# A two-layer graph network with experts: projections ahead of the gates, register loads ahead of the score turn, expert rows weighted before they are stored

**Trace summary.** The page is one execution under the profiler, slowest core; times in us unless marked ns, Lnnn a source line. Parts: engine busy times, 40 slices in busy tenths (PEclk is TensorE's granted clock), DMA queues, the critical chain, the costliest instruction groups (busy, mean ns, idle before and its releaser), DMA issues. The chain is left out here.

```text
span 3295.8 us, 53313 instructions
## 1 busy us (share of the span) xinstructions
PE 2616.7 (79%) x12364; PEld 2121.9 (64%) x12365; DVE 1967.0 (60%) x4264; ACT 1294.8 (39%) x2966; POOL 1718.7 (52%) x1706
## 2 busy tenths in 40 slices
PE   4678788886888888866996558888888856899993
PEld 3556566665666666655996336666666645899993
DVE  4677677765777677665223838888888873311112
ACT  3334343433333333331332235666666444233331
POOL 0777777723777777501553037777777450122220
PEclk9676777787677777765998778888888876799996
DMA  5666666614666665405666357887887402555555
GB/s 100 162 161 155 159 154 159 157 51 128 157 154 157 156 155 153 110 23 210 211 211 176 83 174 232 235 237 230 234 238 235 133 9 95 199 176 183 185 177 153
DMA packets 210649, 532.85 MB, mean 162 GB/s; under 512 B 61684, under 2 KB 101983, under 8 KB 202393
## 3 DMA queue, kind: packets, MB, share of 16 engines
q0 software_dynamic: 95136, 281.78, 32.8%
q1 hardware_dynamic: 112761, 248.51, 24.3%
q10 hardware_dynamic: 2688, 1.82, 0.2%
HBM read 492.29 MB, written 39.68 MB: 161 GB/s over the span
## 5 line engine op out<-in xcount | busy, mean ns | idle before, releaser
L676 POOL DMA_INDIRECT e_rowbuf<-row_tab,e_idx x1422 | 1422.4, 1000 | 727.1 <-issue 327.9
L134 PE MATMUL e_p_z<-e_rowbuf,e_hot 125*126 125x264 f32 (+2 forms) x2880 | 931.3, 480 | 24.2 <-DVE e_rowbuf L944 17.6
L134 PEld LDWEIGHTS e_p_z<-e_rowbuf,e_hot 125*126 125x126 f32 x2880 | 648.6, 236 | 177.2 <-issue 40.8
L134 PE MATMUL e_p_q<-z,e_codet 125*125 x960 | 314.8, 490 | 79.5 <-issue 60.0
L749 ACT ACTIVATE e_zb<-e_p_z 30x264 f32<-30x264 f32 (+1 forms) x480 | 175.2, 379 | 511.1 <-PE e_p_z L134 508.2
L1809 ACT ACTIVATE x_ht<-x_p_h,x_pack 128x128 f32<-128x128 f32 x704 | 201.3, 368 | 434.2 <-PE x_p_h L134 434.2
L134 PEld LDWEIGHTS x_p_h<-x_xt,x_pack 128*128 128x128 f32 x2816 | 336.5, 194 | 6.0
L134 PE MATMUL x_p_h<-x_xt,x_pack 128*128 128x128 f32 x2816 | 336.9, 277 | 0.0
L1730 POOL DMA_INDIRECT y_tab<-x_yb,x_home x120 | 119.2, 994 | 394.4 <-DVE x_yb L1837 391.0
L134 PEld LDWEIGHTS e_p_q<-dwin,e_codet 125*125 125x125 f32 x1920 | 274.6, 228 | 77.9 <-issue 73.8
L134 PE MATMUL x_p_y<-x_w,x_ht 128*128 x1408 | 323.4, 379 | 0.0
(11 more groups left out here) (335 smaller groups left out, 3003.5 us busy)
## 6 DMA issues: line engine op xcount, KB each, us to landing
e_codet<-code_tab SPq DMA_DIRECT2D x144, 610.4 KB
x_pack<-in_pack SPq DMA_DIRECT2D x56, 1030.0 KB, 5.2
x_pack<-in_pack SPq DMA_DIRECT2D x64, 516.0 KB, 3.7
e_rowbuf<-row_tab,e_idx POOLq DMA_INDIRECT x1422, 5.3
x_got<-y_tab SPq DMA_DIRECT2D x20, 560.0 KB
x_w<-in_w SPq DMA_DIRECT2D x16, 512.0 KB, 9.2
x_w<-in_w SPq DMA_DIRECT2D x8, 1024.0 KB, 12.1
row_tab<-kv SPq DMA_DIRECT2D x5, 1120.0 KB
```

What stands on the lines that cost most here:

```text
L134: return nc.tensor.matmul(*args, **kw)
L676: g.indirect_dma_start(out=rowbuf[k][:, q, 0:ATT[l]["ROW"]], out_offset=None, in_=row_tab[l], in_offset=bass.IndirectOffsetOnAxis(ap=idx[k ...
```

**Starting point.**

| what | before |
|---|---|
| median of 3 runs | 3288.68 us |
| lowest and highest | 3283.74 and 3292.13 us |
| the profiled execution's own time | 3298.31 us |
| its span in the trace | 3295.8 us |
| TensorE, VectorE, GpSimd, ScalarE busy | 79%, 60%, 52%, 39% |
| granted TensorE clock, mean | 0.801 |

**Reference program.**

```python
def _layernorm(x, axis=-1, eps=1e-05):
    m = jnp.mean(x, axis=axis, keepdims=True)
    v = jnp.var(x, axis=axis, keepdims=True)
    return (x - m) / jnp.sqrt(v + eps)

def gat_layer(h, W, a_src, a_dst, src, dst, concat):
    hp = (h @ W.T).reshape(n, nh, nf)
    e = (hp[src] * a_src).sum(-1) + (hp[dst] * a_dst).sum(-1)
    e = jnp.where(e > 0, e, NEG_SLOPE * e)
    ...                                   # softmax over the edges of each dst
    out = jax.ops.segment_sum(hp[src] * alpha[..., None], dst, num_segments=n)

def _L0_ffn_ref(x, ...):                  # 16 experts, hidden 512, top 2
    topk_vals, topk_idx = jax.lax.top_k(x @ gate_w + gate_b, K)
    topk_w = jax.nn.softmax(topk_vals, axis=-1)
    ...
    moe = jnp.sum(topk_w[..., None] * sel, axis=2)
    y = x + moe
    return (y - mu) / jnp.sqrt(var + EPS) * gamma + beta

def _L1_gnn_ref(h, src, dst, W_qkv, ...): # 8 heads
    score = jnp.einsum('ehd,ehd->eh', q[dst], k[src]) * SCALE
    ...                                   # softmax over the edges of each dst
    h_new = jax.ops.segment_sum(attn[:, :, None] * v[src], dst, num_segments=n)
    h_out = jnp.transpose(h_new, (0, 2, 1)).reshape(n, DIM)
    return (h_out + h) @ W_out + b_out

def _L1_ffn_ref(x, ...):                  # 8 experts, hidden 1024, top 2 of softmax
    xn = (xt - mu) * jax.lax.rsqrt(var + LN_EPS)
    xe = xn[None, :, :] * ln_g[:, None, :] + ln_b[:, None, :]
    h = jax.nn.gelu(xe @ W1 + b1, approximate=False)     # per expert
    y = h @ W2 + b2
    out = (weights[:, :, None] * sel).sum(axis=1)

x = x + _L0_gnn_ref(_layernorm(x), ...)
x = x + _L0_ffn_ref(_layernorm(x), ...)
x = x + _L1_gnn_ref(_layernorm(x), src, dst, ...)
x = x + _L1_ffn_ref(_layernorm(x), ...)
return x
```

**Modification.** Third merge: all 25 windows are projected ahead of all gates, the first ten windows' sums of parts are added by VectorE, and GpSimd writes the normalised rows of the first ten windows. A few idle products stand at TensorE's start of each merge. Third edge pass: the five window registers are loaded ahead of the score turn, which moves from the end of a batch to the start of the next. Experts: the two weights of a row travel with it in two more columns of the gathered table, and each expert row is weighted before it is stored. The first stage then adds plain rows; the second stage writes x to a table first, and each block's scatter adds into it, one after the other; a copy from table to output ends the kernel.

```diff
+        xn_tab = [nc.dram_tensor(f"xn_tab{f}", (N, D + 2), F32).ap() for f in range(2)]
+        y_tab = nc.dram_tensor("y_tab", (2 * N + 128 * FFN[0]["NBLK"], D), F32).ap()
+        sum_tab = nc.dram_tensor("sum_tab", (N + 128, D), F32).ap()
 
...
+            TURNS = (None, None) if dots else (2, 4)
             name = f"e{l}_"
...
-                    def spread(n, k, turn=None):
-
-
-                        wins = windows_of(mybir.EngineType.PE, n)
+                    def spread(n, k, turn=None, wins=None):
+
+                        if wins is None:
+                            wins = windows_of(mybir.EngineType.PE, n)
                         pe.wait_ge(s_codet, n + 1)
 
-                        if ahead:
-                            spread(n + 1, (k + 1) % K, turn=n if dots else None)
+                        if dots:
+                            wins = windows_of(mybir.EngineType.PE, n + 1) if ahead else None
+                            turn_scores(n)
+                        if ahead and dots:
+                            spread(n + 1, (k + 1) % K, turn=n, wins=wins)
+                        elif ahead:
+                            spread(n + 1, (k + 1) % K)
                         elif dots:
                             turn_maxima(n)
...
 
                     spread(0, 0)
-                    turn_scores(0)
                     if not dots:
...
+                        for j in range(10):
+                            pool.wait_ge(s_tg, j + 1)
+                            g.tensor_scalar(z[:, j, :], xcur[:, j, :], rtwo[:, j:j + 1], stwo[:, j:j + 1],
+                                            ALU.mult, ALU.add).then_inc(s_first, 1)
 
...
+                            mm(p_w[1][0:W, 0:128], ones[:, 0:W], ident[:], start=True, stop=True)
+                    idle(3)
                     pe.wait_ge(s_in, 16)
...
                         pe.wait_ge(s_ev, NW + 2)
-                        outward(pe, 0, 15)
+                        outward(pe, 0, NW)
                         pe.wait_ge(s_gld, 32)
-                        gates(pe, 0, 5)
-                        outward(pe, 15, 20)
-                        gates(pe, 5, 10)
-                        outward(pe, 20, NW)
-                        gates(pe, 10, 15)
-                        gates(pe, 15, 20)
-                        gates(pe, 20, NW)
+                        gates(pe, 0, NW)
 
...
+                        def gated(j):
+
+                            gate_features(act, j, j + 1)
+                            if j >= 10:
                                 a.activation(z[:, j, :], xcur[:, j, :], ACT.Identity, scale=rtwo[:, j:j + 1],
                                              bias=stwo[:, j:j + 1]).then_inc(s_st, 1)
 
-                        outward_features(act, 0, 10)
+                        outward_features(act, 2, 15)
                         root(act, lt, 0, s_var, s_std)
                         root_twice(act, 0)
-                        outward_features(act, 10, 12)
+                        outward_features(act, 15, 20)
                         once(0, 0, 5)
-                        outward_features(act, 12, 15)
-                        gated(0, 5)
+                        outward_features(act, 20, NW)
                         once(0, 5, 10)
-                        outward_features(act, 15, 20)
                         root(act, lt, 1, s_var, s_std)
                         root_twice(act, 1)
-                        gated(5, 10)
-                        once(1, 10, 15)
-                        outward_features(act, 20, NW)
+                        for j in range(5):
+                            gated(j)
                         root(act, lt, 2, s_var, s_std)
                         root_twice(act, 2)
-                        gated(10, 15)
-                        once(1, 15, 20)
-                        gated(15, 20)
-                        once(2, 20, NW)
-                        gated(20, NW)
+                        once(1, 10, 12)
+                        for j in range(5, NW):
+                            gated(j)
+                            if j + 7 < NW:
+                                once(1 if j + 7 < 20 else 2, j + 7, j + 8)
 
                 @block.vector
...
+                                                       ALU.mult)
+                                if c >= 10:
+                                    last.then_inc(s_part, 1)
+
+                        def row_sum(dve, c):
+
+                            mine = (part, more)[c // 5 % 2]
+                            dve.wait_ge(s_ln, c + 5)
+                            v.drain()
+                            vd(v.tensor_tensor(mine[0][:], mine[0][:], mine[1][:], ALU.add))
...
                         scaled(0)
-                        scaled(5)
+                        row_sum(dve, 0)
                         sums_open(1)
                         sums_open(2)
+                        scaled(5)
+                        row_sum(dve, 5)
                         sums_close(1)
                         sums_close(2)
-                        dve.wait_ge(s_bias, 10)
-                        attended(dve, 0, 3)
+                        dve.wait_ge(s_row, 10)
                         scaled(10)
-                        attended(dve, 3, 5)
+                        dve.wait_ge(s_bias, NW)
+                        attended(dve, 0, 5)
+                        scaled(15)
                         attended(dve, 5, 10)
                         moments_open(stats, lt, 0, s_var)
-                        scaled(15)
+                        scaled(20)
                         moments(0)
-                        dve.wait_ge(s_bias, 15)
-                        attended(dve, 10, 15)
-                        scaled(20)
+                        attended(dve, 10, 20)
+                        moments_open(stats, lt, 1, s_var)
+                        attended(dve, 20, 22)
+                        moments(1)
+                        attended(dve, 22, NW)
+                        moments_open(stats, lt, 2, s_var)
                         dve.wait_ge(s_gld, 32)
                         logits(dve, 0, 5)
-                        dve.wait_ge(s_bias, 20)
-                        attended(dve, 15, 20)
-                        moments_open(stats, lt, 1, s_var)
-                        logits(dve, 5, 10)
-                        moments(1)
-                        dve.wait_ge(s_bias, NW)
-                        attended(dve, 20, NW)
-                        moments_open(stats, lt, 2, s_var)
-                        logits(dve, 10, 15)
                         moments(2)
-                        logits(dve, 15, NW)
+                        logits(dve, 5, NW)
...
...
                                allow_small_or_imprecise_dtypes=True).then_inc(s_const, 1)
-                        g.iota(spare[:], pattern=[[128, NBLK]], base=2 * N + 1, channel_multiplier=1,
+                        g.iota(spare[:], pattern=[[128 if f == 0 else 0, NBLK]], base=2 * N + 1 if f == 0 else N,
+                               channel_multiplier=1,
                                allow_small_or_imprecise_dtypes=True).then_inc(s_const, 1)
 
                     @block.sync
                     def _(sp):
                         fetch(sp)
-                        sp.wait_ge(s_xn[f], 32 * len(GROUPS))
+                        if f == 1:
+                            split_rows(sp, lambda lo, hi: sum_tab[0:N, :].rearrange("(w p) d -> p w d", p=W)[lo:hi],
+                                       lambda lo, hi: xcur[lo:hi, 0:NW, :], s_init)
+                            for c in range(KC):
+                                sp.dma_start(sum_tab[N:N + 128, c * 128:(c + 1) * 128], ones[:]).then_inc(s_init, 16)
+                        sp.wait_ge(s_pair, 1)
+                        sp.dma_start(xn_tab[f].rearrange("(w p) d -> p w d", p=W)[:, :, D:D + 2], pair[:],
+                                     allow_slow_non_contiguous=True).then_inc(s_xn[f], 16)
+                        sp.wait_ge(s_xn[f], 32 * len(GROUPS) + 16)
 
...
                                                   op0=ALU.mult, op1=ALU.add))
+                        dve.wait_ge(s_ee, 1)
+                        vd(v.tensor_scalar(dd[:], ee[:], 1.0, None, ALU.add))
+                        vd(v.reciprocal(wt2[0][:], dd[:]))
+                        v.tensor_tensor(wt2[1][:], ee[:], wt2[0][:], ALU.mult)
+                        v.drain()
+                        v.tensor_copy(pair[:, :, 0], wt2[0][:])
+                        v.tensor_tensor(pair[:, :, 1], wt2[1][:], wt2[0][:], ALU.subtract)
+                        v.drain().then_inc(s_pair, 1)
...
+                        v.tensor_scalar(later[:], filled_by, float(N), None, ALU.is_gt)
...
                     s_xt = sem(name + "xtp")
+                    s_gain, s_yt = sem(name + "gain"), sem(name + "yt")
                     s_xs = sem(name + "xs")
...
                             pool.wait_ge(s_ys, b + 3)
```

(154 more changed lines are left out.)

39 lines of the change are left out of this document (19 added, 20 removed).

**Estimate beforehand.** The third edge pass was taken as bound by a ring of VectorE and TensorE, the end by VectorE alone with its memory traffic: 3288.7 - 38 - 17 - 7 - 3 + 18 = 3242 us, range 3205 to 3285.

**Effect.** Faster: a run takes 1.3% less time than it did.

The changed kernel takes 3246.65 us (median of 4 runs, 3246.53 to 3254.0) against 3289.13 us before: ratio 0.9873, 95% interval 0.9855 to 0.9892, so 36 to 48 us less. Its profiled execution has a span of 3244.8 us, where that of before had 3295.8 us (3298.31 us by its own time, longer than each timed run of that kernel); the traces scatter by some 10 us in the first two edge passes, whose code is the same.

What follows compares the result with a forecast made beforehand.

Steps and rivals of the forecast that it cites:

- Register loads ahead of the score turn: Third edge pass: window registers loaded while scores are still being made, about 0.9 of 1.27 us a batch hidden; 38 us less.
- the ring should pass most of it on: Third edge pass: the loop of VectorE and TensorE shortens by most of the hidden load time, 47 x 0.8 = 38 us.
- The third merge: Reordered third merge, behind the third edge pass: some 3 us less.
- The end: Kernel end: one 3.2 MB copy in memory replaces 39 us where only VectorE works; 17 us saved.
- The adding scatters, said to stay hidden: Second expert stage: scatters adding in memory, one after another, are all hidden if under 7 us; a block takes 7.4 us.
- The way to the other side: Second stage: 9 us adding scatters pace 56 blocks, 90 us more, 3332 us; slower by over 0.3% given 0.10.
- Starting values and pairs: Expert stages: 3.2 MB written before the first expert weights, and weights' pairs sent in 8-byte pieces in both; 18 us more.
- The 5 us that the forecast gave to the pairs' transfers: Both expert stages: the weights' pairs go out in 8-byte pieces, an estimated 5 us more.
- the 13 us for the 3.2 MB: Second expert stage: starting values written in front of the first expert weights at 246 GB/s, 13 us more.
- The first stage's combination in 10 wide additions instead of 50 weighted ones: First expert stage: combining rows with 10 wide additions in place of 50 weighted ones gives some 7 us.

**Why the forecast time held and its sum did not.**

The forecast was 3242 us and the time is 3246.65 us, 42 us less than before. That the total held is luck: one gain that was put 33 us too high met two gains put 10 and 19 us too low and a cost put 8 us too high. The main cause of the measured gain is the end of the kernel and the third merge: in the traces they are 27.0 and 22.1 us shorter. Put alone into the old kernel, the merge change took 19 us off (ratio 0.9943, 0.9923 to 0.9963) and the expert change, with the new end, 15 us (0.9955, 0.9939 to 0.9971).

**Register loads ahead of the score turn, forecast 38 us: wrong.** The step that failed is "the ring should pass most of it on": that what TensorE saves ahead of the score products shortens the loop of TensorE and VectorE, and the pass with it. The first half was right: TensorE's 60 us of loads vanished into its wait for the scores, which rose from 57 to 93 us, and VectorE's waits for the maxima and the products fell by 51 us together. But the pass went only from 700.0 to 695.1 us, about 3 us in the mean of three traces of either order, and with the loads moved alone the kernel took 3280.6 us, ratio 0.9986 (0.9966 to 1.0006). The forecast never looked at GpSimd, which issues ten gathers a batch: 468 of 1.091 us, with 115.6 us of its own issue between them, fill 626 of the 700 us; it waited only 32 us for TensorE, and the last gather starts 39 us before the end of the pass. VectorE met the next limit at once; its wait for gathered rows rose from 26 to 72 us. With two of ten gathers left out, the old order took 687.1 us and the new one 653.1 us: the loads are worth 34 us where the gathers do not stand behind them, close to the 38 forecast. The price was right, the neighbour was missed. Whether it is GpSimd's instructions that set the pace or the transfers that they start is not told apart: the gathers took a median of 0.946 us but up to 2.53 us, and the DMA engines moved 222 GB/s in this pass.

**The third merge, forecast 3 us: its size was wrong.** The stage went from 147.5 to 125.4 us. Three things show in the traces. First, what VectorE and GpSimd did to each other. These lines of the timeline of before stand ahead of the first projection:

```profile
2670.33 1.49 DVE L1454 TENSOR_TENSOR m_part<-m_acc,m_sm 125x1280 f32<-125x1280 f32 x1
2670.49 4.06 POOL L1159 TENSOR_TENSOR z<-z,m_part 125x1280 f32<-125x1280 f32 x1 [1.90 <-DVE m_part L1454]
2671.73 4.18 DVE L1454 TENSOR_TENSOR m_more<-acc2x,m_sm 125x1280 f32<-125x1280 f32 x1
2674.73 3.92 POOL L1162 TENSOR_TENSOR z<-z,m_part 125x1280 f32<-125x1280 f32 x1 [0.17 <-POOL z L1159]
2675.83 4.16 DVE L1454 TENSOR_TENSOR m_more<-m_acc,m_sm 125x1280 f32<-125x1280 f32 x1
2678.61 4.12 POOL L1159 TENSOR_TENSOR z<-z,m_more 125x1280 f32<-125x1280 f32 x1
...
2682.97 2.90 DVE L1360 TENSOR_TENSOR m_sm<-m_sm,acc2x 125x80 f32<-125x80 f32 x1
...
2686.87 0.27 ACT L1239 ACTIVATE m_sm<-m_sm 125x80 f32<-125x80 f32 x1 [13.00 <-DVEq L1365]
...
2688.60 0.36 ACT L1048 ACTIVATE m_to<-m_p_to 128x250 f32<-128x250 f32 x1
```

An operation that takes VectorE 1.49 us alone takes 4.18 us beside a GpSimd addition; one of 0.24 us takes 2.90 us. ScalarE then stands 13.0 us for these sums before it takes their exponentials, and only behind them it reads the first projected window, which TensorE had turned from 2678.79 us on. After the change VectorE adds the first windows itself:

```profile
2661.85 1.49 DVE L1487 TENSOR_TENSOR m_part<-m_part 125x1280 f32<-125x1280 f32 x1
2663.42 1.49 DVE L1488 TENSOR_TENSOR z<-z,m_part 125x1280 f32<-125x1280 f32 x1
...
2665.50 0.38 ACT L1054 ACTIVATE m_to<-m_p_to 128x250 f32<-128x250 f32 x1 [1.67 <-PE m_p_to L1032]
...
2666.75 0.26 ACT L1258 ACTIVATE m_sm<-m_sm 125x80 f32<-125x80 f32 x1
```

The Trainium skill, SBUF — State Buffer, section "Who interferes with whom", says that a VectorE instruction with two SBUF inputs contends with a GpSimd instruction that reads SBUF, and that the order of issue decides which of them is blocked. The lines agree: VectorE's operation of 2682.97 us ends at 2685.87 us, when GpSimd's addition, which had started at 2682.90 us and takes 2.88 us, is done too.

Second, ScalarE's order. In the changed kernel it reads the first two projected windows ahead of those exponentials, in the old one behind them. The first read comes 35.2 instead of 48.8 us after the start of the merge. Of these 13.6 us, TensorE's earlier turn (34.8 instead of 39.0 us) makes 4.2, and 9.4 lie between the turn and the read (0.4 instead of 9.8 us), where the order acts. The exponentials themselves start after 36.5 instead of 47.1 us, so the sums are earlier by 10.6 us as well.

Third, the projections stand closer together, 53.5 instead of 70.9 us for 25 windows, before and then after:

```profile
2688.60:2759.50 70.90, 47.67 (x201) 38.45 (x202) 36.45 (x94) 27.09 (x65) 20.87 (x6) 0.70 0.06 19
...
PE m_p_to L1026 <- ACT m_to L1048: 24.3, 5, 9.7
```

```profile
2665.50:2719.00 53.50, 31.00 (x142) 24.25 (x143) 46.40 (x94) 13.75 (x37) 20.89 (x6) 0.81 0.00 0
...
PE m_p_w L135 <- DVE xcur L1062: 9.3, 1, 9.3
PE m_p_o L135 <- DVE xcur L1062: 7.7, 2, 6.8
```

The first 60 products of the gates no longer stand between them. TensorE waited 24.3 us for ScalarE's copies (9.7 of them ahead of this stretch) and now waits 2.5 us for them and 17.0 us for VectorE. The granted clock is 0.81 instead of 0.70, and most turns run at 272 ns (the 2.4 GHz level) instead of 415 (the 1.2 GHz level). TensorE's idle products do not cause that: without them, in one run, the turns took 272 ns, the stretch had a clock of 0.78, and the merge took 126.1 us. Between 0.78 and 0.81 the clock made no difference to the stretch, 53.8 and 53.5 us, with VectorE busy for 46.4 us in both; how much of the 17.4 us comes from the step up from 0.70 is not shown. The gates, now all behind the projections, take 8.9 us more. The new orders and VectorE's sums were not tried apart, so how the 22 us divide between them is open.

**The end, forecast 17 us less: right in kind, 27 us in size.** What was mis-sized is the copy. At 246 GB/s it would take 13 us if its 3.2 MB count once and 26 us if reading and writing add up, and the forecast took 22 us, between the two. It took 13.4 us from issue to the end, the count of once, in place of the 39 us in which 6.4 MB were read, combined and 3.2 MB written: 25.5 us less. The other 1.5 us lie between the last scatter's issue and the first transfer behind it (11.0 instead of 12.5 us).

**The adding scatters, said to stay hidden: right.** They land after 5.3 us, a block takes 7.2 us, and GpSimd waited for a scatter once, 2.9 us. The way to the other side that the forecast named, an adding scatter of 9 us that sets the pace of 56 blocks and costs 90 us, did not come. The Trainium skill, DMA: Bandwidth & Descriptors, section "Rules for kernel authors", asks for the wait on the earlier scatter's semaphore, since an addition reads its target and writes it later; here GpSimd stood 2.9 us in this wait, and no run tried the kernel without it.

**Starting values and pairs (each row's two weights), forecast 18 us more: too much.** The second stage pays 7.6 us from routing to last scatter (1.6 + 4.1 + 1.9), the first stage 2.8 us. The 5 us that the forecast gave to the pairs' transfers came from no row. Most of the 13 us for the 3.2 MB was hidden: they are issued at 2767.7 us, while routing still computes to 2796.6 us. But not all of it. VectorE had the pairs ready at 2772.2 us, and their transfer stood in SyncE's queue behind the starting values and the spare rows (`ones`):

```profile
L1692 DVE TENSOR_TENSOR x_pair<-x_wt x2: 179/179/179, 1511.3 to 2772.0; 125x25 f32<-125x25 f32 x2
L1603 SPq DMA_DIRECT2D xn_tab<-x_pair x2: 279/306/333, 1511.5 to 2791.4; - x2
```

```profile
2769.61 16.27 SPq L223 DMA_DIRECT2D sum_tab<-xcur  x1
2785.92 5.42 SPq L1601 DMA_DIRECT2D sum_tab<-ones  x2
2791.39 0.33 SPq L1603 DMA_DIRECT2D xn_tab<-x_pair  x1
```

The first gather of a block then starts 5.2 us after the last table instead of 1.5 us. In the first stage, which has no starting values, the pairs go out at 1511.5 us, as soon as they are ready, and the first gather starts 1.5 us after the last table. So the 3.7 us look like the price of the queue and not of the pairs; no run issued the pairs first.

**The first stage's combination in 10 wide additions instead of 50 weighted ones, forecast 7 us less: somewhat too much.** 4.8 us with the expert change alone (146.3 to 141.5 us), 3.5 us in the changed kernel (142.8 us).

**What to carry to other kernels.**

Before a wait inside a ring is priced, look at every engine that feeds the ring and add its issue to its busy time: GpSimd's gathers and issue filled 89% of this pass, though its share of the whole profile was 52%. A hidden gain is not lost: with the gathers thinned the same edit was worth 34 us. And where GpSimd helps VectorE with elementwise work, read VectorE's slowest instances beside its median; here a 0.24 us operation that took 2.9 us was a collision. Moving the addition to VectorE can be the faster way. Last, a small transfer that the next stage waits for is worth issuing ahead of large ones that nothing waits for yet: here it stood 19 us in the queue behind them, which no run has tried the other way round.

**What the runs showed of the hardware beyond that.**

An indirect scatter that adds in memory lands no later than a plain one in the same stage (a median of 5.3 against 5.5 us), though its instruction on GpSimd takes 1.60 instead of 0.99 us. A copy from memory to memory of 3.2 MB took 13.4 us; its two transfers landed 11.1 and 11.6 us after their issue. These are the lines of its stretch, 3200 to 3245 us, in the view of transfers:

```profile
out<-sum_tab SPq DMA_DIRECT2D x1, 2800.0 KB, 11.1
out<-sum_tab SPq DMA_DIRECT2D x1, 325.0 KB, 11.6
sum_tab<-x_yb,x_home POOLq DMA_INDIRECT x4, 3.7
```
